# A macaron block (gated FFN, attention, gated FFN) on one core: sixteen transposes in one run, gate products moved in the last pass, row statistics moved in the first FFN

## The diff under test

Four things change. In the attention loop from its second pass on, `th` of row t+3 follows `attention_rows` in pass t, where `th` of row t+2 stood behind the r product; it writes bank 2 instead of bank 0 (for rows from 4 on), so the v product of the next pass waits for `x1`. The three gates' c products then stand together ahead of the o product. In the last pass two of the three gates' c products stand ahead of `y_rows`' transposes. Each gate's first two x products wait for the high part alone. In the first FFN the statistics of the row three ahead are split between the halves in another way.

```diff
@@ bn statistics in the first FFN (VectorE, slot0)
                     if ahead and hf == 0:
                         wait(dve, f"x{t + 3}_loaded", 16)
+                        for n in range(0 if t else 2, 2):
+                            bn_part(X[:, t + 3], 0, 1 - par, n, "bn0")
                     wait(dve, f"gate1_{hf}", GATES * (t + 1))
                     forget(t, cols, ps_c, ps_c).then_inc(s(f"fc1_{hf}"), 1)
-                    if ahead:
-                        for n in range(NT)[half_tiles(hf)]:
+                    if ahead and hf == 1:
+                        for n in range(2 if t else 0, NT):
                             bn_part(X[:, t + 3], 0, 1 - par, n, "bn0")
@@ x1 (VectorE)
+        ps_th = bank[0:1] * 4 + bank[2:3] * 4
-                v_e.scalar_tensor_tensor(out=flat(x1[:, par]), in0=ps_t[:], ...
+                v_e.scalar_tensor_tensor(out=flat(x1[:, par]), in0=ps_th[t][:], ...
@@ VectorE, slot1
-                if nxt2 and before2:
-                    front1(t + 2, par)
                 if nxt2 and before:
                     stats1(t + 2, par)
...
                                       ALU.subtract).then_inc(s("x2_lo"), 1)
+                if before and t + 3 < T:
+                    front1(t + 3, qpar)
                 if nxt:
                     low_a(t + 1, qpar)
@@ TensorE, th
                 else:
-                    wait(pe, "x2_lo", t - 3)
-                transpose4(ps_t, H[:, t]...
+                    wait(pe, "kv", t - 2)
+                transpose4(ps_th[t], H[:, t]...
@@ TensorE, slot1
+                    if t >= 2 and nxt2:
+                        wait(pe, "x1", t + 3)
                     mixed(ps_v[:], 1, par, "v_mm")
                     mixed(ps_r[:], 2, par, "r_mm")
...
-                    elif nxt2 and t > 1:
-                        th(t + 2)
                 if now:
                     if before:
                         wait(pe, "c2_lo", tp)
-                        gates_c(tp, (0, 1))
+                        gates_c(tp, range(GATES))
...
                     if not now:
                         for n in range(3):
                             out2_x(n)
+                        wait(pe, "c2_lo", tp)
+                        gates_c(tp, (0, 1))
                     wait(pe, "y2", tp + 1)
...
-                    if nxt2:
-                        wait(pe, "x1", t + 3)
+                    if t == 1:
+                        wait(pe, "x1", 4)
                     else:
                         wait(pe, "x2_lo", tp)
                     transpose4(ps_t, y_rows[:, qpar]).then_inc(s("t2"), 1)
...
-                if now and before:
+                if before and not now:
                     gates_c(tp, (2,))
-                elif before:
-                    wait(pe, "c2_lo", tp)
-                    gates_c(tp, range(GATES))
                 if nxt and before:
                     t1(t + 1, qpar)
...
                 if now:
                     attention_rows(t)
+                if before and t + 3 < T:
+                    th(t + 3)
...
                 if before:
-                    wait(pe, "x2_lo", tp + 1)
+                    wait(pe, "x2_hi", tp + 1)
                     for g in range(GATES):
-                        product3(ps_gate[g][:], wx_hi[:, g], wx_lo[:, g], x_hi[:, tp], x_lo[:, tp],
-                                 tp == 0, True).then_inc(s("gate2_mm"), 1)
+                        t_e.matmul(ps_gate[g][:], wx_hi[:, g], x_hi[:, tp], start=tp == 0, stop=False)
+                        t_e.matmul(ps_gate[g][:], wx_lo[:, g], x_hi[:, tp], start=False, stop=False)
+                        wait(pe, "x2_lo", tp + 1)
+                        t_e.matmul(ps_gate[g][:], wx_hi[:, g], x_lo[:, tp], start=False,
+                                   stop=True).then_inc(s("gate2_mm"), 1)
```

More of the change, by code:

```diff
@@ L617, in front1 @@
                 wait(dve, "z1", t - 1)
-                v_e.scalar_tensor_tensor(out=flat(x1[:, par]), in0=ps_t[:], scalar=0.5, in1=flat(X[:, t]),
+                v_e.scalar_tensor_tensor(out=flat(x1[:, par]), in0=ps_th[t][:], scalar=0.5, in1=flat(X[:, t]),
                                          op0=ALU.mult, op1=ALU.add).then_inc(s("x1"), 1)
@@ L846, in th @@
                 else:
-                    wait(pe, "x2_lo", t - 3)
-                transpose4(ps_t, H[:, t].rearrange("p (n d) -> p n d", n=NT)).then_inc(s("th"), 1)
+                    wait(pe, "kv", t - 2)
+                transpose4(ps_th[t], H[:, t].rearrange("p (n d) -> p n d", n=NT)).then_inc(s("th"), 1)
             pe.wait_ge(s("gate1_0"), GATES * T)
```

## The computation

```python
def ffn(x):                      # x: (8, 512, 128); the scan is over the 8 rows
    def step(c, xt):
        ft = sigmoid(xt @ wf.T + c @ uf.T + bf)
        it = sigmoid(xt @ wi.T + c @ ui.T + bi)
        gt = tanh(xt @ wc.T + c @ uc.T + bc)
        return ft * c + it * gt, None
    c_final, _ = lax.scan(step, broadcast(in_c), x)
    return tanh(x @ wo.T + c_final @ uo.T + bo)

def attn(x):
    xn = layernorm(x, ln_w, ln_b); prev = shift_by_one_token(xn)
    k, v = mix(xn, prev, tmk) @ Wk.T, mix(xn, prev, tmv) @ Wv.T
    r = sigmoid(mix(xn, prev, tmr) @ Wr.T)
    S_seq = scan over tokens of S = sigmoid(decay_w) * S + k * v
    return x + r * (S_seq @ Wo.T)

x = x + 0.5 * ffn(layernorm(x))
x = x + attn(layernorm(x))
x = x + 0.5 * ffn(layernorm(x))
```

## The kernel as it stood

| what | value |
|---|---|
| time, median of 3 runs | 175.17 us (175.11 to 175.65) |
| the profiled execution's own time, its span | 175.1 us, 173.3 us |
| PE (TensorE matmul) busy | 159.2 us (92%) |
| DVE (VectorE) busy | 130.0 us (75%) |
| ACT (ScalarE) busy | 110.4 us (64%) |
| POOL (GpSimd) busy | 107.3 us (62%) |
| chain that ended last | PE 52%, POOL 14%, DVE 14%, issue 11%, ACT 5%, DMA 2% |
| granted TensorE clock | full in all 40 slices of the span |

### One profiled run, no edit

The page is one execution under the profiler, slowest core; times in us unless marked ns, Lnnn a source line. Parts: engine busy times, 40 slices in busy tenths (PEclk is TensorE's granted clock), DMA queues, the critical chain, the costliest instruction groups (busy, mean ns, idle before and its releaser), DMA issues.

```text
span 173.3 us, 2904 instructions
## 1 busy us (share of the span) xinstructions
PE 159.2 (92%) x865; PEld 126.2 (73%) x865; DVE 130.0 (75%) x377; ACT 110.4 (64%) x226; POOL 107.3 (62%) x201
## 2 busy tenths in 40 slices
PE   6879899999989899979999999999999999699991
PEld 2569798899857586848778688786876866477780
DVE  2997999886857466688969969789696686816354
ACT  3578898889534645688667686694766843514560
POOL 1895578665712889899978798899795350800000
PEclk9999999999999999999999999999999999999999
DMA  6930000000000000000000000000000000000066
GB/s 183 357 127 0 6 2 0 2 4 0 0 2 4 0 0 0 0 0 4 2 0 0 0 2 6 0 0 0 0 0 4 0 0 0 4 0 0 4 242 242
DMA packets 2897, 5.18 MB, mean 30 GB/s; under 512 B 449, under 2 KB 449, under 8 KB 2881
## 3 DMA queue, kind: packets, MB, share of 16 engines
q1 hardware_dynamic: 2592, 4.72, 7.6%
q10 hardware_dynamic: 288, 0.27, 0.4%
HBM read 2.89 MB, written 2.10 MB: 29 GB/s over the span
## 4 chain that ended last, share of the span: by engine, by line
PE 52%; POOL 14%; DVE 14%; issue 11%; ACT 5%; DMA 2%; DVEq 0%; POOLq 0%; ACTq 0%
PE bank L735 12%; PE bank L737 11%; PE bank L736 11%; PE bank L741 9%; PE bank L927 5%; POOL ig L411 4%; POOL sc L350 3%; DVE s_sb L683 2%; DVE bn L482 2%; DMA X<-x 2%; DVE kv L680 1%; DVE X L703 1%; PE bank L976 1%; PE bank L979 1%; PE bank L977 1%
## 5 line engine op out<-in xcount | busy, mean ns | idle before, releaser
L165 ACT ACTIVATE y_rows<-X,sc 128x128 f32<-128x128 f32 x54 | 22.3, 484 | 15.0 <-POOL sc L324 12.7
L735 PE MATMUL bank<-c_hi,wc_hi 128*128 128x256 f32 (+1 forms) x71 | 25.2, 354 | 0.7 <-DVE c_lo L600 0.7
L736 PE MATMUL bank<-c_hi,wc_lo 128*128 128x256 f32 (+1 forms) x71 | 23.1, 325 | 0.0
L737 PE MATMUL bank<-c_lo,wc_hi 128*128 128x256 f32 (+1 forms) x71 | 23.1, 325 | 0.0
L425 POOL TENSOR_SCALAR res<-x,sc 128x128 f32<-128x128 f32 x32 | 21.0, 665 | 0.6 <-POOL sc L331 0.4
L735 PE MATMUL bank<-a_hi,mix_hi 128*128 128x512 f32 x48 | 19.1, 399 | 0.0
L736 PE MATMUL bank<-a_hi,mix_lo 128*128 128x512 f32 x48 | 19.0, 396 | 0.0
L737 PE MATMUL bank<-a_lo,mix_hi 128*128 128x512 f32 x48 | 19.0, 395 | 0.0
L322 POOL TENSOR_TENSOR sc<-sc,minus_half 128x4 f32<-128x4 f32 x16 | 17.9, 1122 | 1.3
L411 POOL TENSOR_TENSOR ig<-gate 128x256 f32<-128x256 f32 x16 | 11.8, 737 | 10.2 <-ACT gate L214 9.1
L214 ACT ACTIVATE gate<-bank,v_cols 128x256 f32<-128x256 f32 x42 | 16.6, 468 | 2.2 <-PE bank L737 2.2
(11 more groups left out here) (120 smaller groups left out, 406.1 us busy)
## 6 DMA issues: line engine op xcount, KB each, us to landing
X<-x SPq DMA_DIRECT2D x8, 256.0 KB, 5.2
out<-X SPq DMA_DIRECT2D x8, 256.0 KB, 2.0
w_t<-weights SPq DMA_DIRECT2D x2, 256.0 KB, 5.2
w_t<-weights ACTq DMA_DIRECT2D x1, 256.0 KB, 3.8
v_cols<-vectors ACTq DMA_DIRECT2D x1, 5.5 KB, 3.1
```

Of the source, the lines that this page charges most:

```text
L165: i = sc_e.activation(dst[:, n], src[:, n], ACT.Identity, scale=sc[:, ln, par, scale_at, n:n + 1], bias=sc[:, ln, par, bias_at, n:n + 1])
L735: t_e.matmul(dst, w_hi, r_hi, start=start, stop=False)
L736: t_e.matmul(dst, w_lo, r_hi, start=False, stop=False)
L737: return t_e.matmul(dst, w_hi, r_lo, start=False, stop=stop)
```

## Forecast, written ahead of the run

TensorE was taken as nearly the bound of the attention loop, 11.1 of 11.31 us a pass. Gains of 1.0 (six passes), 0.6 (last pass) and 0.1 us (first FFN) sum to 1.7: 175.17 to 173.5 us, range 172.2 to 174.7.

## Timing with the edit

Faster: a run takes 0.86% less time than it did.

The changed kernel takes 173.84 us (median of 8 runs, 173.08 to 175.09) against 175.19 us (8 runs, 175.07 to 176.47): the ratio is 0.9914, 95% interval 0.9885 to 0.9943. The change is faster by about 1.4 us, 0.9%.

The account below looks back on a forecast made before the run.

Parts of the forecast that it names:

- The bound of the loop: Attention loop: TensorE's own work makes 11.1 of a pass's 11.31 us, so about 0.2 us of each pass is waiting.
- The term: Attention loop: six passes gain 0.15 to 0.2 us each, 1.0 us in all.
- The wait of `ro`'s transposes for VectorE: Attention loop: a new wait that keeps the gain from being more than 1.0 us; no size of its own given.
- filling the wait for the scan: Attention loop: a third gate's products, 0.70 us, go where the scan is waited for and bring t1 forward by as much.
- The last pass: Last attention pass: six c products, 1.40 us, go into TensorE's 1.83 us gap ahead of y_rows' transposes; 0.6 us counted.
- The first FFN: First FFN's loop: moving VectorE's row statistics out of the half's path shortens another path; 0.1 us counted.
- The way to a slower time: Attention loop: TensorE waits for a_lo or x1 about 0.5 us in each of four passes, giving 177.0 us; slower 0.09.

## Afterwards

### Why the prediction was right, and where it was not

The prediction was 173.5 us, and 173.84 us was measured. The places of the gain were right, but that the sum came so close is partly luck: the loop and the last pass gained 2.1 us where 1.6 were counted, and in the changed kernel's trace 1.0 us was lost ahead of the loop, where 0.1 was counted as a gain.

The main cause of the gain is that TensorE waits less in the attention loop and in the last pass, with the same work. Six passes of the loop (second to eighth o product, the product with the scan's output) went from 67.87 to 66.73 us, and the stretch from the last o product to the first transposes of the second FFN's output from 19.69 to 18.71 us. With the row statistics of the first FFN put back, both gains stayed to 0.01 us and the kernel took 173.28 us: they alone carry the change.

**The bound of the loop.** The prediction counted TensorE's own work in a pass as 11.1 us, and so 0.2 us of waiting to be had in each of six passes, 1.0 us in all. For the four passes with sixteen transposes the bound was right, but they gained 0.30 us together: three went from 11.27 to 11.35 us down to 11.18 or 11.19, and the first got longer, from 11.24 to 11.34. The last two of the six had only twelve transposes, since no row was left for th, the transposes of the first FFN's tanh output. Their own work was 0.44 us less, so by the same count 0.7 us of each was waiting, and they gained most: from 11.37 and 11.31 to 10.95 and 10.89 us. The term measured 1.14 us; that it came out near is luck, for the prediction spread evenly what came for three quarters from two passes. The wait of `ro`'s transposes for VectorE, which was said to keep the gain down, measured 0.07 us in a pass.

**What the loop's gain needs.** The prediction put it down to the third gate's c products (those with the recurrent state) filling the wait for the scan, and took the move of th and x1 for a cost that might eat it. The runs show that neither works without the other in the passes with th. With the third gate's products put back alone, the six passes took 68.36 us, and TensorE waited for the scan again. With th and x1 put back alone they took 68.91 us: x1 and its statistics then keep VectorE from `ro`, and TensorE waits for `ro`. And a part that the prediction passed over weighed as much as any: with the wait for the low part put back ahead of all x products, the kernel took 176.40 us against 173.84, since in the passes without th nothing else covers VectorE's 0.69 us for the low part, and where th stands there it doesn't cover all of it (11.42 us a pass instead of 11.18). Two of three x products don't need the low part. In the last two passes, either of the two undone took the whole gain back: 11.36 and 11.31 us with the third gate's products back, 11.42 and 11.36 with the wait back.

**The last pass.** It was said that six of nine c products move into TensorE's gap, and 0.6 of their 1.40 us were counted, since they would hold up the transposes behind them. They did, by 0.44 us, so the gain was 0.98 us. The mechanism was right; the delay was put too large. With this part undone the kernel took 176.00 us, 2.2 us more. Only 1.0 us of that is the order of the products: the gap had grown to 2.42 us and TensorE's clock fell to half, which cost 1.37 us. So this part also guards the loop's gain.

**The first FFN.** 0.1 us was counted as a gain for the moved row statistics. There was none: the loop's period stayed at 5.16 us, and ScalarE still waits there for GpSimd's scalars (0.33 us in a row before, 0.69 after), so the move didn't shorten what closes the loop. Added to the kernel before alone, the move measured 1.0025 (1.0001 to 1.0050). The 0.97 us that the trace of the changed kernel lost up to the first o product begin with a half-rate stretch of TensorE's clock at 9.1 to 12.5 us, ahead of any moved instruction. By GpSimd's third product 0.59 us are lost; then GpSimd waits for the moved statistics, and 0.35 us more are. In a trace with the statistics moved and the clock whole that wait is missing, and the move costs 0.1 us at most. Whether the kernel before would lose the 0.35 us too behind such a stretch wasn't tried. What decides whether the clock falls there stays open. Five of six traces with the move have a slow stretch and neither of two without, but it comes before the moved instructions; and of 19 runs of the kernel before, the five with a mean clock of 0.985 to 0.987 took 175.44 to 175.74 us, where the median of all was 175.28.

**The way to a slower time** was that x1 and a_lo come late behind th. It didn't happen: the k products followed the x products without a gap in the passes of the changed kernel, and the v product never waited for x1.

### What to carry to other kernels

Count an engine's own work pass by pass before saying how much waiting there is to remove: here the passes at the end of the loop had less work and more waiting, and gained most from the better order. When products are brought forward to fill one wait, look at what they had covered in their old place; here two other moves were needed to cover it. And split a wait by what each instruction reads: two of three products needed only the high part, and without that split the whole gain was gone.

### What the runs showed of the hardware that was not expected

TensorE's clock fell to half behind an idle gap of 2.42 us in the last pass, and not behind gaps of 1.83 us (before) and 1.33 us (after) in the same place: 0.50 granted, 1.2 instead of 2.4 GHz and products 0.43 instead of 0.233 us apart. The Trainium skill, page "TensorE: Matmul & The Clock Gate", section "What's actually happening", names these two levels and says that how busy the engine has been sets which one is granted; this trace agrees. So an order that only lengthens a gap can cost more than the gap: here 0.59 us of idle time more went with 1.37 us of slower products.

The clock in the records can miss a slow stretch. The kernel with the moved statistics alone shows 1.00 in this stretch, with PE busy all the time:

```profile
8.00:10.00 2.00, 2.00 (x10) 2.00 (x11) 1.57 (x8) 0.58 (x3) 1.89 (x3) 1.00 0.94 360
```

Yet three products of 256 columns took 0.99 us there, and 0.60 in the kernel before. Here the durations of the rows tell the speed, and the clock's column doesn't.
